# Down products of pairs 12 to 19 in f32r parts, one accumulation by rows from pair 12, and the routing weights multiplied in by VectorE ahead of the hidden product

### What does this kernel compute?

```python
xn = layernorm(x)
s = attention(xn)            # over the 128 channels, one head, with its own layernorm, plus xn
logits = xn @ router_w.T
topk_vals, topk_idx = top_k(logits, 8)
dense_w = zeros(T, E).at[arange(T)[:, None], topk_idx].add(softmax(topk_vals))
g = einsum('th,efh->etf', xn, gate_w)
u = einsum('th,efh->etf', xn, up_w)
h = silu(g) * u
out_e = einsum('etf,ehf->eth', h, down_w)
ffn = einsum('te,eth->th', dense_w, out_e)
return x + s * silu(ffn)
```

### What was edited?

Pairs 12 to 15 leave the form by tokens: `ROWS = 12` makes `route` hold ten patterns (four of one expert each, six of the mixed pairs), and from pair 12 on every down product has features on the partitions, 256 tokens wide, four pairs behind. `acc` is turned behind pair 16's up, not pair 20's. The routing weight is no longer multiplied by GpSimd into h: VectorE multiplies silu(gate), which now stays in PSUM, by the pattern into `s_buf`, and then makes h. For pairs 12 to 19 the down product is three f32r products. ScalarE makes the first parts of h and of the down weight, GpSimd h's residue, VectorE the weight's residue, two pairs behind. At the end both halves of the result wait for the last product. Attention's steps move: the transposed routing weights from pair 10 to 6, `Z` from 10 to 9, `MIX`, `FOLD`, `Z_T`, `OUT` one later; `arg` lies in PSUM; two more weight splits are made at earlier pairs.

```diff
@@ -23,10 +23,13 @@
 DVE_LO = (1,)
-EXTRA = (10, 12, 14)
+EXTRA = (8, 10, 11)
+ROWS, WHOLE = 12, 20
+PART_RING, WD_RING = 4, 5
 WARM_UP, WARM_MID, WARM_END = 10, 0, 2
-OTHER, BIAS, DENSE_T, Z, GRAM, KEYS, SCORES, MIX, FOLD, Z_T, OUT = 7, 9, 10, 10, 11, 12, 13, 17, 18, 19, 20
+TOKENS_T, LOADS, OTHER, DENSE_T, BIAS, Z, GRAM, KEYS, SCORES, MIX, FOLD, Z_T, OUT = 4, 8, 6, 6, 9, 9, 11, 12, 13, 18, 19, 20, 21
...
@@ -47,8 +50,8 @@
     def downs_after(n):
-        own = [n - OWN_LAG] if 0 <= n - OWN_LAG < E else []
-        return own + ([n - CROSS_LAG] if n - CROSS_LAG >= E else [])
+        tokens = [n - OWN_LAG] if 0 <= n - OWN_LAG < ROWS else []
+        return tokens + ([n - CROSS_LAG] if n - CROSS_LAG >= ROWS else [])
@@ -64,7 +67,7 @@
         misc = psum[:, 7, :]
-        ffn_ps = [down_ps[k][:, 0:P] for k in range(CH)]
+        ffn_ps = down_ps[ROWS % DOWN_RING]
         x_ps = [up_ps[UP_RING - 1 - j][:, 0:P] for j in range(CH)]
@@ -73,7 +76,11 @@
         h = sb("h", [P, H_RING, 2 * T])
-        route = sb("route", [P, CROSS, T])
+        h_hi = sb("h_hi", [P, PART_RING, 2 * T], F32R)
+        h_lo = sb("h_lo", [P, PART_RING, 2 * T], F32R)
+        wd_hi = sb("wd_hi", [P, WD_RING, 2, P], F32R)
+        wd_lo = sb("wd_lo", [P, WD_RING, 2, P], F32R)
+        route = sb("route", [P, E - ROWS + CROSS, T])
         acc = sb("acc", [P, CH, D])
...
@@ -186,18 +194,22 @@
-        def patterns(n, cols):
-            a, b = cross_groups(n)
+        def patterns(n):
+            a, b = (n - ROWS,) * 2 if n < E else (E - ROWS + g for g in cross_groups(n))
             if a == b:
-                return route[:, a:a + 1, cols].broadcast_to([P, 2, cols.stop - cols.start])
-            return route[:, a:b + 1, cols]
-        def weigh_cuts(n):
-            return [half(k) for k in range(CH)] if n == PAIRS - 1 else [slice(0, T)]
-        def weighed(m, k):
-            return m - E + 1 + (k if m == PAIRS - 1 else 0)
+                return route[:, a:a + 1, :].broadcast_to([P, 2, T])
+            return route[:, a:b + 1, :]
+        def routes_of(n):
+            return (n - ROWS if n < E else E - ROWS + max(cross_groups(n))) + 1
+        def strip_row(r):
+            return CROSS + r if r < E - ROWS else r - (E - ROWS)
+        def in_parts(m):
+            return ROWS <= m < WHOLE
...
@@ -248,7 +260,10 @@
                 if n >= GATE_RING:
-                    pe.wait_ge(s_silu, n - GATE_RING + 1)
+                    if n - GATE_RING < ROWS:
+                        pe.wait_ge(s_silu, n - GATE_RING + 1)
+                    else:
+                        pe.wait_ge(s_weigh, n - GATE_RING - ROWS + 1)
                 if n == 0:
@@ -276,18 +291,27 @@
             def turn_acc():
-                pe.wait_ge(s_acc, CH * E)
+                pe.wait_ge(s_acc, CH * ROWS)
                 for k in range(CH):
-                    nc.tensor.matmul(ffn_ps[k], acc[:, k, :], ident[:, :], start=True, stop=False)
-            def down_cross(m, k, stop=False):
-                pe.wait_ge(s_weigh, weighed(m, k))
+                    nc.tensor.matmul(ffn_ps[:, half(k)], acc[:, k, :], ident[:, :], start=False, stop=False)
+            def down_rows(m):
+                if in_parts(m):
+                    pe.wait_ge(s_hlo, m - ROWS + 1)
+                    pe.wait_ge(s_wdlo, m - ROWS + 1)
+                else:
+                    pe.wait_ge(s_hid, m + 1)
                 for b in range(2):
-                    last = nc.tensor.matmul(ffn_ps[k], stage[:, m, 2, b, :],
-                                            h[:, m % H_RING, b * T + k * P:b * T + (k + 1) * P],
-                                            start=False, stop=(stop and b == 1))
-                return last
+                    tokens = slice(b * T, (b + 1) * T)
+                    if in_parts(m):
+                        wd, hh, hl = wd_hi[:, m % WD_RING, b, :], h_hi[:, m % PART_RING, tokens], h_lo[:, m % PART_RING, tokens]
+                        nc.tensor.matmul(ffn_ps, wd, hh, start=(m == ROWS and b == 0), stop=False)
+                        nc.tensor.matmul(ffn_ps, wd, hl, start=False, stop=False)
+                        last = nc.tensor.matmul(ffn_ps, wd_lo[:, m % WD_RING, b, :], hh, start=False, stop=False)
+                    else:
+                        last = nc.tensor.matmul(ffn_ps, stage[:, m, 2, b, :], h[:, m % H_RING, tokens], start=False, stop=(m == PAIRS - 1 and b == 1))
+                last.then_inc(s_rows, 1)
@@ -309,14 +333,13 @@
             def bias_products():
-                pe.wait_ge(s_dense, 1)
+                pe.wait_ge(s_dTcopy, 1)
                 pe.wait_ge(s_cols, 16)
             def dense_transpose():
-                pe.wait_ge(s_biasc, 2)
-                pe.wait_ge(s_wide, CH)
+                pe.wait_ge(s_wide, 2 * CH if ROWS < E else CH)
                 for j in range(CH):
...
@@ -373,14 +396,13 @@
                 up(n)
-                if n == E + CROSS_LAG:
-                    turn_acc()
                 for m in downs_after(n):
-                    if m < E:
+                    if m < ROWS:
                         down_own(m)
                     else:
-                        for k in range(CH):
-                            down_cross(m, k)
+                        down_rows(m)
+                if n == ROWS + CROSS_LAG:
+                    turn_acc()
                 if n == DENSE_T:
@@ -399,10 +421,8 @@
                     att_out()
-            for k in range(CH):
-                for m in LATE:
-                    last = down_cross(m, k, stop=(m == PAIRS - 1))
-                last.then_inc(s_ffn[k], 1)
+            for m in LATE:
+                down_rows(m)
@@ -419,9 +439,22 @@
                 act.wait_ge(s_gate, n + 1)
-                if n >= S_RING:
+                if S_RING <= n < ROWS:
                     act.wait_ge(s_hid, n - S_RING + 1)
-                nc.scalar.activation(s_buf[:, n % S_RING, :], gate_ps[n % GATE_RING], ACT.Silu).then_inc(s_silu, 1)
+                g = gate_ps[n % GATE_RING]
+                nc.scalar.activation(s_buf[:, n % S_RING, :] if n < ROWS else g, g, ACT.Silu).then_inc(s_silu, 1)
+            def split_down_hi(m):
+                act.wait_ge(s_wload[m], 16)
+                if m - WD_RING >= ROWS:
+                    act.wait_ge(s_rows, m - WD_RING - ROWS + 1)
+                nc.scalar.copy(wd_hi[:, m % WD_RING, :, :], stage[:, m, 2, :, :]).then_inc(s_wdhi, 1)
+            def split_h_hi(m):
+                act.wait_ge(s_hid, m + 1)
+                if m - PART_RING >= ROWS:
+                    act.wait_ge(s_rows, m - PART_RING - ROWS + 1)
+                nc.scalar.copy(h_hi[:, m % PART_RING, :], h[:, m % H_RING, :]).then_inc(s_hhi, 1)
@@ -442,9 +475,10 @@
                     nc.scalar.copy(denseT[:, :], misc[:, 0:T]).then_inc(s_dTcopy, 1)
-                if n == MIX:
+                if n == MIX - 1:
                     act.wait_ge(s_sum, 1)
                     nc.scalar.activation(probs[:, :], probs[:, :], ACT.Identity, scale=sm[:, 3:4]).then_inc(s_w, 1)
+                if n == MIX + 1:
                     act.wait_ge(s_M, 1)
@@ -456,6 +490,9 @@
                     split_hi(c)
+                if in_parts(n - 1):
+                    split_h_hi(n - 1)
+                    split_down_hi(n - 1)
                 if n == Z:
...
@@ -480,13 +517,12 @@
-            def weigh(n):
-                pool.wait_ge(s_hid, n + 1)
-                pool.wait_ge(s_route, max(cross_groups(n)) + 1)
-                hn = h[:, n % H_RING, :].rearrange("p (b t) -> p b t", b=2)
-                for cols in weigh_cuts(n):
-                    nc.gpsimd.tensor_tensor(hn[:, :, cols], hn[:, :, cols], patterns(n, cols), ALU.mult
-                                            ).then_inc(s_weigh, 1)
+            def split_h_lo(m):
+                pool.wait_ge(s_hhi, m - ROWS + 1)
+                if m - PART_RING >= ROWS:
+                    pool.wait_ge(s_rows, m - PART_RING - ROWS + 1)
+                nc.gpsimd.tensor_tensor(h_lo[:, m % PART_RING, :], h[:, m % H_RING, :],
+                                        h_hi[:, m % PART_RING, :].bitcast(F32), ALU.subtract).then_inc(s_hlo, 1)
...
@@ -505,9 +541,6 @@
             for n in range(PAIRS):
-                for c in ahead(n):
-                    if lo_on_pool(c):
-                        split_lo(pool, c)
                 if n == OTHER + 1:
@@ -517,9 +550,12 @@
                     nc.gpsimd.tensor_tensor(rr[:, :], r2[:, :], rstd[:, :], ALU.mult).then_inc(s_r2, 1)
-                if n >= E:
-                    weigh(n)
-                if n == FOLD:
+                for c in ahead(n):
+                    if lo_on_pool(c):
+                        split_lo(pool, c)
+                if in_parts(n - 1):
+                    split_h_lo(n - 1)
+                if n == TOKENS_T:
                     pool.wait_ge(s_xlo, CH)
@@ -540,13 +576,32 @@
+            def weigh(n):
+                dve.wait_ge(s_silu, n + 1)
```

(64 more changed lines are left out.)

### What does the profiler show before the change?

How to read it: one execution, slowest core, us unless ns; L and a number is a source line. 1 busy time by engine, 2 the same in 40 slices (tenths; PEclk the granted TensorE clock), 3 DMA queues, 4 the chain that set the end, 5 groups by cost and what they waited for, 6 DMA issues and landing times.

```text
span 67.6 us, 1454 instructions; the slowest of 8 cores (67.1 to 67.6 us)
## 1 busy us (share of the span) xinstructions
PE 63.5 (94%) x506; PEld 62.0 (92%) x506; DVE 41.6 (62%) x122; ACT 29.9 (44%) x61; POOL 39.6 (59%) x46
## 2 busy tenths in 40 slices
PE   3999999999999999999999999999999999999920
PEld 3999899999999999999989798999998999999910
DVE  1244898576755409998994667877999544340330
ACT  0715475786253075908816742574333344030110
POOL 5144453989843039789993998089316699708000
PEclk9999999999999999999999999999999999999999
DMA  0878999998948999999993000000000000000011
GB/s 0 178 115 216 233 336 295 302 336 275 228 89 250 290 316 338 327 344 346 349 326 147 25 0 0 0 0 10 0 0 0 5 0 10 0 0 0 0 39 39
DMA packets 5015, 9.74 MB, mean 144 GB/s; under 512 B 656, under 2 KB 2192, under 8 KB 5008
## 3 DMA queue, kind: packets, MB, share of 16 engines
q1 hardware_dynamic: 4720, 9.57, 46.9%
q10 hardware_dynamic: 288, 0.07, 0.5%
HBM read 9.51 MB, written 0.13 MB: 143 GB/s over the span
## 4 chain that ended last, share of the span: by engine, by line
PE 94%; DVE 1%; ACT 0%; issue 0%
PE psum L272 21%; PE psum L240 17%; PE psum L246 16%; PE psum L243 16%; PE psum L287 8%; PE psum L294 8%; PE psum L337 2%; PE psum L355 1%; PE psum L281 1%; PE psum L364 1%; PE psum L314 1%; PE psum L299 1%; PE psum L351 1%; PE psum L307 1%; PE psum L345 0%; DVE yT L694 0%
## 5 line engine op out<-in xcount | busy, mean ns | idle before, releaser
L185 POOL TENSOR_TENSOR w_lo<-stage,w_hi 128x512 fp32r<-128x512 f32 (+1 forms) x22 | 26.8, 1236 | 13.5 <-ACT w_hi L418 12.8
L240 PE MATMUL psum<-x,w_hi 128*128 128x256 f32 x88 | 26.7, 304 | 0.0
L246 PE MATMUL psum<-x,w_lo 128*128 128x256 f32 x88 | 25.0, 284 | 0.0
L243 PE MATMUL psum<-x,w_hi 128*128 128x256 f32 x88 | 24.9, 283 | 0.0
L548 DVE TENSOR_TENSOR h<-s_buf,psum 128x512 f32<-128x512 f32 x22 | 15.1, 685 | 12.4 <-PE psum L246 9.0
L424 ACT ACTIVATE s_buf<-psum 128x512 f32<-128x512 f32 x22 | 13.1, 596 | 16.7 <-PE psum L246 16.7
L418 ACT CAST w_hi<-stage 128x512 fp32r<-128x512 f32 (+1 forms) x24 | 13.6, 582 | 8.0 <-DMA stage<-w_all 7.9
L240 PEld LDWEIGHTS psum<-x,w_hi 128*128 128x128 f32 x88 | 16.7, 190 | 0.4 <-issue 0.2
L272 PE MATMUL psum<-stage,h 128*128 128x128 f32 x128 | 16.9, 275 | 0.0
L243 PEld LDWEIGHTS psum<-x,w_hi 128*128 128x128 f32 x88 | 16.8, 190 | 0.1
L246 PEld LDWEIGHTS psum<-x,w_lo 128*128 128x128 f32 x88 | 16.7, 190 | 0.1
(11 more groups left out here) (105 smaller groups left out, 40.9 us busy)
## 6 DMA issues: line engine op xcount, KB each, us to landing
stage<-w_all SPq DMA_DIRECT2D x20, 384.0 KB, 15.6
stage<-w_all SPq DMA_DIRECT2D x2, 256.0 KB, 5.6
col_sb<-columns SPq DMA_DIRECT2D x1, 322.0 KB, 11.1
stage<-w_all SPq DMA_DIRECT2D x2, 128.0 KB, 3.7
x_sb<-x SPq DMA_DIRECT2D x1, 128.0 KB, 10.6
bqk_bc<-bias_row SPq DMA_DIRECT2D x1, 128.0 KB, 13.9
xT_sb<-xT SPq DMA_DIRECT2D x1, 128.0 KB, 13.6
outT<-yT SPq DMA_DIRECT2D x2, 64.0 KB, 1.6
```

Of the source, the lines that this page charges most:

```text
L185: eng.tensor_tensor(cut(w_lo, c % W_RING, piece), cut(stage, c, piece), cut(w_hi, c % W_RING, piece).bitcast(F32), ALU.subtract).then_inc( ...
L240: nc.tensor.matmul(out, hi, x2[:, 0, :], start=True, stop=False)
L243: nc.tensor.matmul(out, hi, x2[:, 1, :], start=False, stop=False)
L246: last = nc.tensor.matmul(out, lo, x2[:, 0, :], start=False, stop=True)
```

### How fast was the old version?

| | before |
|---|---|
| time, median of 3 runs | 69.6 us (69.42 to 69.76) |
| the profiled execution | 69.37 us, span 67.6 us on its slowest core |
| spans of the 8 cores | 67.1 to 67.6 us |
| granted TensorE clock, mean of a core | 0.994 to 1.000 |
| PE busy | 63.5 us (94%), 506 records |
| VectorE (DVE) busy | 41.6 us (62%) |
| ScalarE (ACT) busy | 29.9 us (44%) |
| GpSimd (POOL) busy | 39.6 us (59%) |
| chain that ended last | PE 94%, DVE 1% |
| HBM read | 9.51 MB |

### What happened to the run time?

New time over old: 1.0312, so slower.

| | before | after |
|---|---|---|
| time, median of 4 runs | 69.68 us (69.42 to 69.83) | 72.12 us (71.6 to 73.07) |
| ratio of the times | | 1.0312, 95% interval 1.0262 to 1.0362 |
| profiled execution | 69.37 us | 71.94 us |
| spans of the cores in it | 67.1 to 67.6 us | 68.9 to 70.1 us |
| granted TensorE clock in it | 0.994 to 1.000 | 0.995 to 1.000 |

Times are medians of all executions, while ratios leave out those over 1.5% above the fastest of the same kernel and those in which one half of the cores lagged at a lower clock. The weight loads of two products that follow each other without a wait start about 0.12 us apart. "Waits before weight loads" are what the distance between two starts has over 0.12 us, where that is over 0.06 us, added up core by core from 6 us on; the steady 0.21 us between the loads of the closing f32 products is left out.

What follows compares the result with a forecast made beforehand. The prediction took TensorE to bound the kernel wherever the change acts, on 94% of the chain that ended last. It summed -1.4 + 0.5 + 0.4 = -0.5 us to 69.1 us, range 68.3 to 70.5.

Steps and rivals of the forecast that it cites:

- TensorE saves 0.18 us a pair, 1.4 us in all: Down products of pairs 12 to 19: six f32r products, about 0.71 us, replace f32's 0.89 us, saving 1.4 us.
- The end gives back 0.5 us: Behind the last product: both halves wait for it, adding one silu or step of each kind, about 0.5 us.
- TensorE waits 0.4 us for VectorE: From pair 12, chiefly pairs 14 and 15 with softmax steps and residues contending with GpSimd: 0.4 us of TensorE waiting.
- the way to the other side: Residues queue behind GpSimd, 1 us each; VectorE bounds from pair 14, TensorE waits 1.7 us: 70.4 us; slower, chance 0.34.
- the cheap case: From pair 12: residues of about 0.35 us, VectorE some 1.75 us a pair against TensorE's 2.12 us.

### Why was the prediction wrong?

The forecast was 69.1 us, from 68.3 to 70.5; 72.12 us was measured, 3.1% slower where 0.7% faster was forecast.

**Main cause.** From pair 14 on VectorE had no slack left, and making the down weights' residues there is what used it up. They took it 5.8 us, and TensorE's waits behind 45 us rose from 0.46 to 2.67 us. With seven of the eight residues left out these waits were 0.19 us on seven of the cores. With all of them made by GpSimd they were 0.47 us, the time was 70.2 us in place of 72.12, and the ratio to the kernel before 1.0069 in place of 1.0312. By the ratios that one assignment holds 1.7 of the 2.2 us lost. The runs do not separate the residues' own work (8 times 0.42 us) from the 2.5 us that they stood still beside GpSimd; moving them took away both.

**TensorE saves 0.18 us a pair, 1.4 us in all.** Nearly right. The distance of two pairs was 2.32 us before, with f32 products of 128 columns (47.92 less 45.60 us on one core), 2.30 us with f32 products of 256 columns, and 2.16 us with f32r products. That is 0.16 us a pair, 1.3 us for eight. It was saved, and spent on waits.

**The end gives back 0.5 us.** The mechanism held; the size was somewhat low. From the last product's silu to VectorE's last step it is 1.31 us in place of 0.92 us, and from TensorE's last weight load to the end of the span 4.2 in place of 3.4 us. With the halves finished one after the other, and part of the second half's sum left out, this was 3.4 us again; the ratio fell from 1.0021 to 0.9975, with intervals that overlap.

**TensorE waits 0.4 us for VectorE.** This is the step that failed: the waits grew by 3.3 us in the mean of the cores, 2.2 us of them behind 45 us. The prediction gave VectorE 1.75 us a pair, residue 0.35 us, against 2.12 us of TensorE, and left the margin of 0.37 us to pay for the attention steps. The residue was 0.42 us at best and 0.73 us in the mean, as four of the eight came up against a GpSimd instruction: 2.5 of their 5.8 us are such delay (5.8 less 8 times 0.42). The prediction had named this delay as the way to the other side, at 1 us a residue and 1.7 us of waiting, 70.4 us in all, but its sum took the cheap case. The softmax steps (1.3 us at pair 15, 0.7 us at pair 16) came on top with no slack left, and each wait was for the next thing VectorE had to deliver: h of pair 16 (0.9 us), the residue of pair 15 (0.6 us), the fold (0.7 us).

On such delays the Trainium skill, "SBUF — State Buffer", section "SBUF: two separate sides", says that a VectorE instruction with two SBUF inputs and a GpSimd instruction that reads SBUF take the same pair of ports for a whole instruction, and that the later one stands still and is not merely slowed. The trace agrees: the residue, both inputs in SBUF, took 0.68 to 1.40 us where it met a GpSimd subtraction, always ending 0.28 to 0.29 us behind it, and 0.42 us where it met none. The products h and silu times pattern, with one input in PSUM, took 0.67 to 0.69 us throughout.

**Left out altogether: pairs 8 to 11.** The prediction looked at VectorE only from pair 12 on. But TensorE waited 0.92 us (mean) ahead of pair 9's down product for VectorE's accumulation of pair 7. Ahead of this accumulation stood two new spreads a pair (0.44 us each), and old steps that now took longer: `wqk` 0.42 to 1.29 us on the eight cores in place of 0.34 to 0.35, and each of the two steps of attention's z 1.30 to 1.33 us, where the first had taken 0.35 to 1.29. These steps now lie in an unbroken row of six of GpSimd's weight residues (28.1 to 35.7 us on the slowest core), where the kernel before had three, behind `wqk` (32.0 to 35.8 us). Moving z one pair on only moved the wait to the product that needs z. Moving the spreads later, with the residues at GpSimd, gave 69.8 us, ratio 1.0021 (0.9989 to 1.0053), and a mean wait of 0.50 in place of 0.91 us; but the wait went only on the three cores where a step of z took 0.33 to 0.34 us in place of 1.30, and another kernel with the same late spreads waited 0.89 us. So the rows point at GpSimd's long row and not at the spreads. No run shortened that row, so this is not shown by experiment.

**The sum.** Per core, TensorE's waits grew by 3.3 us in the mean: 0.2 at the start, 0.9 between 16 and 45 us, 2.2 behind. Its last weight load came 1.4 us later, and the end, to the span's last instruction, took 0.8 us more. That is the 2.2 us by which the mean span grew. Of the 1.9 us that the products and what lies between them took less, 1.3 us are the f32r products and some 0.2 us an earlier first product; the rest was not followed up. The prediction had read TensorE's row before the change as one without a gap; by this measure it had 2.2 us of waits, though only 0.46 us of them behind 45 us.

**Open.** With seven residues left out the ratio was still 1.0222 (1.012 to 1.0324), although the median span of a core was 1.35 us shorter. In its four executions 7 of 32 core records had a mean clock under 0.985, in those of the changed kernel none. In the one of them that was traced, TensorE had waited 2.1 us before pair 9 and then ran at half the clock from 37.4 to 40.9 us. Why this kernel met a lower clock more often, and whether the wait brought it, was not tried.

### What carries over to other kernels?

Before work goes to an engine that is off the path, add up that engine's time pair by pair against the bound engine's, with the steps that fall on single pairs, and take contended durations: here a margin of 0.37 us a pair was eaten by delays that averaged 0.31 us. A small subtraction with both operands in SBUF can be better placed on the engine that it would otherwise fight: at GpSimd it took 0.78 us, longer than VectorE's 0.42 us, and still the ratio fell from 1.0312 to 1.0069. Look at the pairs that moved steps land on, not only at those whose arithmetic changes, and at what the other engine has running there. And compare a wait core by core with the durations ahead of it before you credit an edit with its going: a mean that halved was three cores of eight.

### What did the runs show of the hardware?

- One VectorE subtraction (f32, 128x256, both inputs in SBUF) took 417 to 420 ns alone and 675 to 1397 ns where it met a GpSimd subtraction (128x512), ending 0.28 to 0.29 us behind it in all 32 cases of one execution. GpSimd's form of it took 755 to 816 ns.
- A VectorE step with one large SBUF input (z, f32, 128x128) took 0.34 us in a pause of GpSimd's and 1.30 us and more inside a row of GpSimd's subtractions.
- An f32 down product by rows (256 columns) and one by tokens (128 columns) cost TensorE nearly the same: 2.30 and 2.32 us between two pairs. Three f32r products in place of each f32 product saved only 0.14 to 0.16 us of a pair's some 0.87 us.
- On one core, in an execution of 72.9 us, a wait of 2.1 us on TensorE was followed 1.2 us after its end by a granted clock of 0.50 (1.2 GHz) for 3.4 us. Waits of up to 1.2 us at the same place were not followed by one in the profile of the changed kernel.
